# Order of score and maxima items, first values in two halves, and the place of clears and a last sum, in a one-core attention and experts kernel

**Profile.** How to read it: one execution, slowest core, us unless ns; L and a number is a source line. 1 busy time by engine, 2 the same in 40 slices (tenths; PEclk the granted TensorE clock), 3 DMA queues, 4 the chain that set the end, 5 groups by cost and what they waited for, 6 DMA issues and landing times.

```text
span 790.9 us, 19174 instructions
## 1 busy us (share of the span) xinstructions
PE 702.5 (89%) x7212; PEld 433.3 (55%) x7212; DVE 550.8 (70%) x933; ACT 434.4 (55%) x546; POOL 273.2 (35%) x345
## 2 busy tenths in 40 slices
PE   6589998999989899999988999999988989999970
PEld 3444544445453444455434545454445989999970
DVE  7787787777878877876887786868860536422763
ACT  1025654666555466655544665646677556666640
POOL 4700011100522263034133700805400635777671
PEclk9668998999999999998999999989999999999995
DMA  4222452220200143020003322000402212234723
GB/s 124 50 55 48 118 155 56 56 56 16 42 2 2 30 94 84 14 56 3 2 2 67 101 52 47 12 2 22 142 10 59 76 56 69 91 89 112 209 87 109
DMA packets 45738, 49.01 MB, mean 62 GB/s; under 512 B 7025, under 2 KB 35697, under 8 KB 45649
## 3 DMA queue, kind: packets, MB, share of 16 engines
q1 hardware_dynamic: 39932, 36.30, 19.4%
q0 software_dynamic: 4544, 9.38, 3.4%
q10 hardware_dynamic: 1172, 2.11, 0.9%
HBM read 16.99 MB, written 13.47 MB: 39 GB/s over the span
## 4 chain that ended last, share of the span: by engine, by line
PE 62%; DVE 20%; POOL 7%; ACT 6%; issue 3%; DMA 2%; ACTq 0%; POOLq 0%; SPq 0%; DVEq 0%
PE opsum L915 14%; DVE negm L1296 11%; PE slot L999 10%; PE slot L1077 8%; PE slot L972 8%; ACT probs L1195 5%; PE opsum L1092 4%; PE slot L1092 4%; POOL wide_rope L584 3%; PE slot L1016 2%; PE slot L983 2%; PE slot L1010 1%; PE opsum L939 1%; DVE mparts L1401 1%; DMA yk<-y_rows 1%
## 5 line engine op out<-in xcount | busy, mean ns | idle before, releaser
L1195 ACT ACTIVATE probs<-slot 128x1024 f32<-128x1024 f32 (+1 forms) x320 | 297.9, 939 | 240.4 <-PE slot L1010 125.7
L1296 DVE TENSOR_REDUCE negm<-slot 128x2 f32<-128x1024 f32 (+2 forms) x320 | 354.0, 1116 | 82.1 <-PE slot L983 61.3
L915 PE MATMUL opsum<-probs,vaug 128*32 128x256 f32 (+3 forms) x2304 | 183.3, 402 | 2.3 <-ACT probs L1195 2.2
L1609 POOL DMA_INDIRECT y_rows<-xT,xins x78 | 80.8, 1036 | 96.5 <-DVE xT L1359 86.7
L972 PE MATMUL slot<-early,stq 62*128 62x512 f32 (+3 forms) x384 | 76.7, 428 | 10.1 <-DMA stq<-parts 4.5
L999 PE MATMUL slot<-stq,early 64*128 64x512 f32 (+3 forms) x384 | 79.2, 436 | 5.9 <-DVE negm L1296 3.7
L1077 PE MATMUL slot<-xinT,parts 128*128 128x128 f32 x624 | 83.3, 276 | 0.9 <-DVE xinT L1347 0.7
L972 PE MATMUL slot<-stk,stq 62*128 62x512 f32 (+3 forms) x384 | 75.5, 420 | 9.4 <-DVE negm L1296 8.6
L999 PE MATMUL slot<-stq,stk 64*128 64x512 f32 (+3 forms) x384 | 77.4, 429 | 4.9 <-DVE negm L1296 3.9
L915 PEld LDWEIGHTS opsum<-probs,vaug 128*32 128x32 f32 x2304 | 49.1, 109 | 57.2 <-issue 42.2
L1077 PEld LDWEIGHTS slot<-xinT,parts 128*128 128x128 f32 x624 | 75.9, 192 | 2.4 <-DVE xinT L1347 2.0
(11 more groups left out here) (197 smaller groups left out, 806.3 us busy)
## 6 DMA issues: line engine op xcount, KB each, us to landing
stq<-parts SPq DMA_DIRECT2D x116, 64.0 KB
xins<-x_rows SPq DMA_DIRECT2D x78, 65.0 KB, 1.8
stk<-parts SPq DMA_DIRECT2D x64, 64.0 KB
early<-parts SPq DMA_DIRECT2D x52, 64.0 KB
yk<-y_rows SPq DMA_DIRECT2D x6, 512.0 KB, 5.4
w1s<-in_L_ffn_W_dram SPq DMA_DIRECT2D x1, 2048.0 KB, 9.7
stq<-mrow SPq DMA_DIRECT2D x126, 4.0 KB
x_rows<-blank SPq DMA_DIRECT2D x30, 65.0 KB, 2.5
```

The lines of the kernel that those rows point to most:

```text
L915: mm = nc.tensor.matmul(opsum[half][32 * h:32 * h + 32, 512 - w + first:512 - w + last], vaug[g][:, j, h, :], probs[k % RING][:, bank, col ...
L1195: nc.scalar.activation(probs[m % RING][:, :, 0:wide], slot[s][:, :, 0:wide], ACT.Exp, scale=SCALE).then_inc(left[s], 1)
L1296: nc.vector.tensor_reduce(dst, src, AX.X, ALU.max, negate=True).then_inc(left[s], 1)
L1609: nc.gpsimd.indirect_dma_start(y_rows, bass.IndirectOffsetOnAxis(ap=xin[k % XB][:, D:D + 1].bitcast(U32), axis=0), y[k % YB], None).then_i ...
```

**Timings so far.**

- median of three runs: 790.44 us
- profiled execution, its own time: 792.62 us
- span of its trace: 790.9 us
- TensorE clock granted, mean of the span: 0.948
- TensorE matmul busy: 702.5 us (89%)
- TensorE weight load busy: 433.3 us (55%)
- VectorE busy: 550.8 us (70%)
- ScalarE busy: 434.4 us (55%)
- GpSimd busy: 273.2 us (35%)
- chain that ended last, by engine: TensorE 62%, VectorE 20%, GpSimd 7%, ScalarE 6%

**Task.**

```python
q, k, v = (x @ W for W in (Wq, Wk, Wv))            # 16 heads of 8
scores = einsum("bhqd,bhkd->bhqk", rope(q), rope(k)) / 8 ** 0.5
attn = softmax(where(causal, scores, -inf))
x = layernorm(x + einsum("bhqk,bhkd->bhqd", attn, v).reshape(B, S, D) @ Wo)
g = softmax(x @ Wr); top2_w, top2_idx = top_k(g, 2); top2_w /= top2_w.sum(-1)
hid = relu(einsum("bsh,ehf->bsef", x, W1))         # 8 experts, F = 512
expert_out = einsum("bsef,efh->bseh", hid, W2)
x = layernorm(x + sum(take(expert_out, top2_idx) * top2_w))
```

**Patch.** It has four parts. In `frame`, the items E of a unit's first half are put ahead of the maxima that shared their step, instead of behind them; the first unit keeps the old order there. The first values are made in two halves ("VF" 0 and 1), behind ten and twelve steps of maxima instead of behind three. The clears for units 2 and 3 on GpSimd wait for the first split of maxima. At the end, the last steps of batch 2's second norm come behind the last tile, and the store of that batch comes behind the loads of the last batch.

```diff
-def frame(db, g, maxima, extra, start=0, stop=NE, late=0):
+def frame(db, g, maxima, extra, start=0, stop=NE, late=0, scores_first=E_HALF):
...
     for e in range(start, stop):
         share = sum(e_work[start:e + 1]) / sum(e_work[start:])
+        ahead = len(steps) if e < scores_first else None
         while n < len(maxima) and sum(m_work[:n + 1]) <= share * sum(m_work) + 1:
             steps.append(maxima[n])
             n += 1
-        steps.append(("E", db, g, e))
+        steps.insert(len(steps) if ahead is None else ahead, ("E", db, g, e))
         steps += extra.get(e, [])
...
-    steps += first[:3] + [("VF", 1, 0, 0)] + laid(*range(NG)) + first[3:M_HALF + LEAD] + stack(1, 0)
-    steps += frame(1, 0, first[M_HALF + LEAD:], extra, stop=E_HALF)
+    steps += first[:10] + [("VF", 1, 0, 0)] + first[10:12] + [("VF", 1, 0, 1)] + laid(*range(NG)) + first[12:M_HALF + LEAD]
+    steps += stack(1, 0)
+    steps += frame(1, 0, first[M_HALF + LEAD:], extra, stop=E_HALF, scores_first=0)
...
-            73: z(1, 9, 10), 74: z(2, 4), 76: z(2, 5), 78: z(2, 6, 7, 8), 79: z(2, 9, 10)}
+            73: z(1, 9, 10), 74: z(2, 4), 76: z(2, 5), 79: z(2, 6, 7, 8, 9)}
...
-    halves = [("Z", half, 3, 0) for half in range(2)] + [("Z", half, 3, m) for half in range(2) for m in range(1, 6)]
+    halves = [("Z", half, 3, 0) for half in range(2)] + [("Z", 0, 2, 10)]
+    halves += [("Z", half, 3, m) for half in range(2) for m in range(1, 6)]
...
-            def values_first():
+            def values_first(half):
...
                 pe.wait_ge(w_in, 32)
-                for half in range(2):
-                    for t in range(4):
...
-                    mm.then_inc(v_there, 1)
+                for t in range(4):
...
+                mm.then_inc(v_there, 1)
...
                     if kind == "VF":
-                        for half in range(2):
-                            act.wait_ge(v_there, half + 1)
...
+                        act.wait_ge(v_there, m + 1)
...
                         if steps is before and g == 1:
+                            pool.wait_ge(max_split, 1)
                             for later in (2, 3):
                                 clear_queries(later)
                                 stack_keys(nc.gpsimd, later)
```

More of the change, by code:

```diff
@@ L885, in project_first @@
                                      ).then_inc(proj_first, 1)
-            def values_first():
+            def values_first(half):
                 pe.wait_ge(w_in, 32)
-                for half in range(2):
-                    for t in range(4):
-                        mm = nc.tensor.matmul(opsum[half][:, P * t:P * t + P], xT[:, 512 * half + P * t:512 * half + P * t + P],
-                                              wv[:, :], start=True, stop=True, skip_group_check=True)
-                    mm.then_inc(v_there, 1)
+                for t in range(4):
+                    mm = nc.tensor.matmul(opsum[half][:, P * t:P * t + P], xT[:, 512 * half + P * t:512 * half + P * t + P],
+                                          wv[:, :], start=True, stop=True, skip_group_check=True)
+                mm.then_inc(v_there, 1)
             def pv_group(b, steps, db, g, n, part):
@@ L1113, in section @@
                     if kind == "VF":
-                        values_first()
+                        values_first(m)
                     if kind not in IN_SLOT:
@@ L1164, in section @@
                     if kind == "VF":
-                        for half in range(2):
-                            act.wait_ge(v_there, half + 1)
-                            nc.scalar.activation(vraw[:, 4 * half:4 * half + 4, :].rearrange("p a c -> p (a c)"), opsum[half][:, :],
-                                                 ACT.Copy).then_inc(osb_done, 1)
+                        act.wait_ge(v_there, m + 1)
+                        nc.scalar.activation(vraw[:, 4 * m:4 * m + 4, :].rearrange("p a c -> p (a c)"), opsum[m][:, :],
+                                             ACT.Copy).then_inc(osb_done, 1)
                     if kind == "PH" and b + db < B and m not in (2, 3, 4, 5):
```

**Estimate beforehand.** VectorE and its maxima limit the start, TensorE the steady part, and a late store with the loads waiting for it the end. Gains of 7.5, 1.5 and 2 us sum to 11: 790.4 - 11 = 779.4; predicted 779 us, between 773 and 785.

**Outcome.** Change in run time: -0.78%.

The changed kernel took 783.64 us (median of 22 runs, 780.7 to 788.66), beside 792.21 us for the kernel before on the same chips (22 runs, 783.17 to 799.47). The ratio is 0.9922, with a 95% interval of 0.9900 to 0.9943, which is 6.2 us (4.5 to 7.9) of 792.21 us. Measured again on another chip the ratio was 0.9898 (0.9847 to 0.9950). The profiled execution after took 786.47 us, with a span of 784.7 us, against 792.62 and 790.9 us before.

What follows compares the result with a forecast made beforehand.

Steps and rivals of the forecast that it cites:

- the sum: Whole kernel: 7.5 us at the start, 1.5 us in the steady part and 2 us at the end, together 11 us.
- The main cause: Start: VectorE's first maxima split, 6.66 us beside GpSimd's clears, should take a few tenths, giving back about 6.4 us.
- the order of items: Steady part, fourteen first halves: new order wins at most TensorE's idle 0.53 us each, ceiling 7.4 us; counted 1.5 us.
- The forecast's own warning: Fourteen first halves: runs of maxima without scores make TensorE wait 1 us each, ending about 793 us; no own chance given.
- The start: Kernel start, paced by VectorE's maxima: held-back clears and later first values win 7.5 us, carried to the end.
- moving the first values behind more maxima: Start: spares most of VectorE's 2.82 us idle time, but later matmuls cost perhaps 1 us.
- The end: Kernel end: last tile store about 2.2 us earlier, batch's store off the path; counted 2 us.

Runs made afterwards that it cites:

- the start alone: Kernel before with only the first values in two halves behind more maxima and the clears behind the first split; ratio 0.9889 (0.9850 to 0.9927).

**Why the prediction was right in its direction and too large.**

The kernel became faster, as forecast, and the measured 783.64 us lies within the forecast range of 773 to 785 us. But the sum said 11 us, and the ratio gives 6.2 us (4.5 to 7.9); a second measurement on another chip gave 0.9898, or 8.1 us (4.0 to 12.1).

**The main cause** of the gain was read rightly: VectorE's split of the first maxima, 16 elements a partition, was held for 6.66 us while GpSimd cleared four tiles. With nothing changed but one wait, which puts the clears behind that split, the split took 0.17 us, the first exponential came 7.75 us earlier (35.93 us instead of 43.68), and the whole kernel took 0.9918 (0.9880 to 0.9956) of its time. The whole change took 0.9898 on the same chip and 0.9922 in the first measurement: what its other parts give and take together lies within the intervals.

The Trainium skill, "SBUF — State Buffer", section "Who interferes with whom", says that VectorE's `tensor_scalar` can use a port pair that it shares with GpSimd, and that the one that starts first keeps the other out for its whole instruction, while `tensor_reduce` never contends. The traces agree that the `tensor_scalar` was held (6.66 us against 0.17) and that reductions run beside the clears (seven in 7.47 us); but here the hold lasted over all four clears of about 1.75 us, not over one.

**The step that failed is the order of items: a win of 1.5 us was forecast, and in traces with the same time at TensorE's lower clock the new order costs about 4.8 us.** The forecast took TensorE's idle 0.53 us in a first half as something that a new order of score and maxima items can only lower, in each of the fourteen units of attention that it changes, and it counted nothing for TensorE's clock. With three slots, a wait taken from one reader came back at the other: in a unit at the full clock before and after, the third scores waited 0.39 us for ScalarE instead of 0.18, and the unit took 30.91 us instead of 30.54. In the eight units whose clock can be compared at its full level the order cost 0.4 to 1.4 us each, 4.9 us in all. Over all fourteen, two executions with the same 37.5 us at the lower clock took 498.54 us with the old order and 503.59 us with the new, and a line through seven executions (0.36 us for each us at the lower clock) gives the order 4.8 us, an estimate that no row misses by more than 0.6 us. The forecast's own warning, that TensorE would wait for slots for 1 us in each first half, had the mechanism, at about three times its size.

In the run times this cost doesn't show by itself: the new order alone measured 1.0003 (0.9971 to 1.0035). Its runs had a mean clock of 0.951, those of the kernel before 0.947; at 0.951 to 0.952 it took 796.06 us in the mean of three runs, and the kernel before 792.16 us in the mean of seven. By lines through time and clock the runs put the order at 3.3 us alone, and at 1.5 us inside the whole change. Whether the new order itself brings the higher clock, and so pays for itself in part, stays open.

**The start: 7.5 us were forecast, 5.4 to 7.3 us show** at the beginning of unit 1, the second unit of attention, in the four traces that have this part of the change, each against one with the same order (84.15 or 83.58 us). Of the forecast, 6.4 us were for the split, which became 6.49 us shorter. The rest was for moving the first values behind more maxima, which was to win most of VectorE's idle 2.82 us less 1 us. Ahead, the values had filled a time in which TensorE otherwise waits 1.71 us for the load of the second half of the queries; behind, their eight matmuls took 2.07 us, and VectorE waited 1.67 us for them, so by this count 1.15 us of its 2.82 us were won. Whether the move paid is not shown: the clears' wait without the move brought unit 1 10.0 us earlier (84.15 to 74.11), more than with it, but that trace had 13.7 us at the lower clock up to there, the kernel before 30.7 us and the four with the move 23.9 to 30.7 us; and the run times lean the other way, with 0.9889 for the start alone and 0.9918 for the wait alone.

**The end: 2 us were forecast, 3.5 us show.** From the 71st tile to the end the traces have 36.83 to 37.05 us with the old end and 33.12 to 33.93 us with the new one, 36.9 against 33.5 us in the means of four kernels each. The mechanism was half of it: the last store of a tile stood behind a power of 1.67 us and the reduction that fed it, and was to begin 2.2 us earlier. It begins 1.2 us earlier, counted from the last tile's scaling (0.85 us behind it instead of 2.04). The larger part, 2.33 us, was not forecast: from the store's start to the loads it is 2.43 us instead of 4.76, as the store takes 0.96 us in the new place instead of 1.97; the rest of this part was not looked into. Some of it came back: the last sum waits 0.65 us for its load.

With the traces' terms the sum at a given clock is about 6 us for the start and 3.5 us for the end, less 4.8 us for the order, or some 5 us, within the intervals of both measurements. Without the order's cost it would be 9.5 us, above the first one's. The run times of the parts can't settle it to a us: the changed kernel with the old order put back measured 0.9885 (0.9845 to 0.9924), and that interval still reaches the changed kernel's 0.9922.

**What to carry to other kernels.**

When a tiny VectorE instruction shows a duration of microseconds, look at what GpSimd did in that time and put that work behind the instruction; here one wait alone gave about as much as the whole change (0.9918 beside 0.9898 of the time). Before moving work out of a critical stretch, ask what it was filling: here it covered a load. A reordering of items that share a ring of three slots has to be judged by both readers' waits, in units at the full clock. And compare traces at the same time at the lower clock before calling an effect nil: here 5 us lay hidden under it, and the run times of one kernel spread over as much as 16 us.

**What the runs showed of the hardware that was not expected.**

The hold of a VectorE instruction by GpSimd is not limited to one GpSimd instruction: four clears in a row, each begun as the last ended, kept it out until the fourth was over (29.84 to 36.50 us in the trace of before). In the changed kernel the second split began together with one clear of 0.33 us and took 0.36 us, where the others took 0.17. The reductions from PSUM beside four such clears ran without a gap (seven in 7.47 us). And the spread of the run times has a place: four traces of the old order agree to 0.09 us over seven units of attention in which TensorE's granted clock stays full, and differ by 4.5 us over six in which it falls (0.91 in unit 2 of the trace of before). The clock can differ for the same list of items: through the first unit it was 0.79 in two executions of one list and 0.87 in two others.
